# Attention depth first, single column loads and a moved norm in a fused attention and expert kernel

## The diff under test

The three-group `step` goes. Each group now runs through attention on its own (`for g in range(NG)`): statistics, residual and norm of group g, then filters and softmax of group g+1 beside the transposes, logits, top two and routing of group g.

```diff
-            step(1, 0, None)
-            step(2, 1, 0)
-            step(3, 2, 1)
+            for g in range(NG):                       # VectorE
+                stats2(g)
+                ...
+                if g + 1 < NG:
+                    weights_low(2 * g + 2)
+                scales2(g)
+                residuals(g)
+                if g + 1 < NG:
+                    weights_low(2 * g + 3)
+                inverted3(g)
+                shifts3(g)
+                if g + 1 < NG:
+                    filtered(g + 1)
+                    norm3(g, BY_ACT, TG)
+                    largest(g + 1)
+                    ...
+                    spread(g + 1)
+                    top2(g)
+                    for r in range(NB - 1):
+                        if g + 1 == BATCHES[r][1]:
+                            route(r)
```

ScalarE and TensorE follow the same order. In TensorE's, most filler products go or shrink:

```diff
-WAIT_START, WAIT_RED, WAIT_ATTENTION, WAIT_OF, WAIT_Z, WAIT_COUNTS = 100, 16, 36, 20, 16, 34
+WAIT_START, WAIT_STATS, WAIT_RED, WAIT_ATTENTION, WAIT_OF, WAIT_SUMS = 100, 30, 6, 12, 4, 8
+            for g in range(NG):                       # TensorE
+                tokens_out(g)
+                if g + 1 < NG:
+                    biases(g + 1)
+                    transform(g + 1, 0)
+                    transform(g + 1, 1)
+                    projections(g + 1)
+                    keep_busy(WAIT_STATS, pb[1])
+                    turn3(g, 0, turned3[0])
+                    scores(g + 1)
+                    turn3(g, 1, turned3[1])
+                    keep_busy(WAIT_RED, pb[3])
+                    ...
+                    logits(g, route_)
+                    attention(g + 1)
+                    turned_of(g + 1)
+                    spectra_out(g + 1)
+                    keep_busy(WAIT_SUMS, pb[3])
```

The norm after the residual (`norm3`) of a group is five tiles on ScalarE (`BY_ACT = 5`) and three on VectorE, where it was eight on ScalarE for all but the last group. The groups of x are loaded without waiting for each other after the first. The split of the expert weights into halves is made in eight pieces, the high half on GpSimd and the low half on VectorE:

```diff
-            nc.gpsimd.tensor_copy(w13h[:], w13[:]).then_inc(s_w13, 1)
-            pool.wait_ge(s_w13, 1)
-            nc.gpsimd.tensor_tensor(w13l[:], w13[:], w13h[:].bitcast(F32), ALU.subtract).then_inc(s_w13, 1)
+            for c in range(SPLITS):                   # GpSimd
+                part = slice(c * E * 2 * F // SPLITS, (c + 1) * E * 2 * F // SPLITS)
+                nc.gpsimd.tensor_copy(w13h[:, part], w13[:, part]).then_inc(s_w13h, 1)
+            def weights_low(c):                       # VectorE
+                part = slice(c * E * 2 * F // SPLITS, (c + 1) * E * 2 * F // SPLITS)
+                dve.wait_ge(s_w13h, c + 1)
+                V.tensor_tensor(w13l[:, part], w13[:, part], w13h[:, part].bitcast(F32), ALU.subtract).then_inc(s_w13l, 1)
```

In the loop, the columns are loaded one a step:

```diff
-            cols = [pe.alloc_register(f"columns_{k}") for k in range(STEP + AHEAD)]
-            def experts_of(turn, n):
-                pe.load(cols[0:n], columns[0:1, bass.ds(turn * STEP, n)])
-                return [pe.snap(r, min_val=0, max_val=(E - 1) * 2 * F) for r in cols[0:n]]
+            cols = [pe.alloc_register(f"columns_{k}") for k in range(STEP)]
+            def next_column(j, k):
+                pe.load(cols[k % STEP:k % STEP + 1], columns[0:1, bass.ds(j, 1)])
+            def products(j, k, last=False):
+                if not (last and k + AHEAD >= END):
+                    gate_up(j + AHEAD, k + AHEAD, column(k + AHEAD))
+                if not (last and k + AHEAD + 1 >= END):
+                    next_column(j + AHEAD + 1, k + AHEAD + 1)
+                down(j, k, column(k))
```

The last turn has seven steps (`END`), not eight, and GpSimd scatters 39 output tiles (`USED`), not 40. GpSimd no longer computes the reciprocal deviations by a power, neither those of the last group's norm nor those of the early tiles; ScalarE's square root and VectorE's reciprocal do it. For the early tiles that is after the loop, as are the norm and the last addition of four tiles that were inside the last turn:

```diff
-            for j in range(LT):
-                if j == POW_AT:
-                    pool.wait_ge(s_var, 1)
-                    nc.gpsimd.tensor_tensor(rz[:, 0:EARLY_TILES], var[:], half[:], ALU.pow).then_inc(s_rz, 1)
+            for j in range(USED):
-            turn_of(TURNS - 1, normed=0, last=True)
+            turn_of(TURNS - 1, last=True)
+            inverted_deviations(0, 0, EARLY_TILES)
             shifts(0, 0, EARLY_TILES)
-            for k in range(ZT, EARLY_TILES):
+            for k in range(EARLY_TILES):
                 added(k)
+            out_deviations(0, 0, EARLY_TILES)         # ScalarE, after the loop
             act.wait_ge(s_cz, 2)
-            norm_out(ZT, EARLY_TILES)
+            norm_out(0, EARLY_TILES)
```

More of the change, by code:

```diff
@@ L66 @@
 LT = BTURNS[NB - 1] * STEP
+USED = 2 * BT[NB - 1] + E - 1
+END = STEP - (LT - USED)
+BY_ACT = 5
+SPLITS = 8
 W = D + 2
@@ L280, in build @@
         s_held = sem("waits_passed")
-        s_x = sem("x_loaded")
+        s_x = [sem(f"x_loaded_{g}") for g in range(NG)]
         s_front = sem("front_weights_loaded")
@@ L396, in build, with by_act, by_vector @@
         out_dram = out.rearrange("(t p) d -> p t d", p=P)
-        N_EXP = 2
         TOP, RT = 11, 11
-        LEAD = 4
-        REC3, POW_AT = 4, 24
+        def by_act(b):
+            return sum(TS if g == NG - 1 else BY_ACT for g in range(b))
+        def by_vector(b):
+            return b * TG - by_act(b)
         EARLY, PREFIX, ROUTED = 3, 9, 11
@@ L583, in norm3 @@
                                          scale=r3[:, t:t + 1]).then_inc(s_xn2, 1)
[L585 to L630, removed]
@@ L641, in silu, with group @@
                 nc.scalar.activation(gate[:, k % 2, :], pb[2 + k % 2][:, 0:F], ACT.Silu).then_inc(s_silu, 1)
-            deviations1(slice(0, TG), 1)
+            def group(g):
+                return slice(g * TG, (g + 1) * TG)
+            deviations1(group(0), 1)
             norm1(0, 0, TG)
-            deviations1(slice(TG, 3 * TG), 2)
-            step(0, None, None)
-            step(1, 0, None)
-            step(2, 1, 0)
-            step(3, 2, 1)
-            step(None, NG - 1, NG - 2)
-            step(None, None, NG - 1)
+            deviations1(group(1), 2)
+            spectrum(0)
+            exponents(0)
+            norm1(1, 0, TS)
+            of_out(0)
+            z_out(0)
+            deviations1(slice(2 * TG, NT), 3)
+            norm1(1, TS, TG)
+            for g in range(NG):
+                if g + 1 == NG:
+                    high(0, 0)
+                    high(1, 1)
+                deviations2(g)
+                if g + 1 < NG:
+                    spectrum(g + 1)
+                deviations3(g)
+                if g + 1 < NG:
+                    norm3(g, 0, BY_ACT)
+                    turned3_out(g, 0)
+                    exponents(g + 1)
+                    turned3_out(g, 1)
+                    of_out(g + 1)
+                    z_out(g + 1)
+                if g + 1 == NG - 1:
+                    act.wait_ge(s_gap, EARLY_TILES // TG)
+                    nc.scalar.activation(e2[:, 0:EARLY_TILES], gap[:, 0:EARLY_TILES], ACT.Exp, scale=-1.0).then_inc(s_e2, 1)
+                if g + 2 < NG:
+                    norm1(g + 2, 0, TG)
+            norm3(NG - 1, 0, TS)
+            silu(0, 0)
+            turned3_out(NG - 1, 0)
+            turned3_out(NG - 1, 1)
             def hidden_out(j, k):
@@ L711, in late_first_rows, with out_deviations @@
                                          scale=wt1[:, k:k + 1]).then_inc(s_zal, 1)
+            def out_deviations(i, first, end):
+                act.wait_ge(s_sumz, i + 1)
+                nc.scalar.activation(sdz[:, first:end], varz[:, first:end], ACT.Sqrt, bias=eps[:],
+                                     scale=1.0 / D).then_inc(s_sdz, 1)
+            out_deviations(0, 0, EARLY_TILES)
             act.wait_ge(s_cz, 2)
-            norm_out(ZT, EARLY_TILES)
+            norm_out(0, EARLY_TILES)
             act.wait_ge(s_wt, 6)
@@ L719, in _ @@
                     late_first_rows(i + 1)
-                act.wait_ge(s_sumz, i + 2)
-                nc.scalar.activation(sdz[:, first:end], varz[:, first:end], ACT.Sqrt, bias=eps[:],
-                                     scale=1.0 / D).then_inc(s_sdz, 1)
+                out_deviations(i + 1, first, end)
                 act.wait_ge(s_cz, 2 * (i + 2))
@@ new lines, in stats2, with scales2 @@
+            def stats2(m):
+                for t in range(TG):
+                    if t % TS == 0:
+                        hold(s_y, SEQS * m + t // TS + 1)
+                    V.bn_stats(st2[:, t, :], y[:, t // TS, t % TS * P:(t % TS + 1) * P]).then_inc(s_st2, 1)
+                dve.wait_ge(s_st2, TG * (m + 1))
+                moments(st2, mean2[:], dif2[:], m2_2[:], sq2[:], var2[:], s_half2, s_sq2, s_var2, m + 1)
+            def scales2(m):
+                dve.wait_ge(s_sd2, m + 1)
+                V.reciprocal(r2[:], sd2[:]).then_inc(s_r2, 1)
+                dve.wait_ge(s_r2, m + 1)
+                V.scalar_tensor_tensor(shift2[:, m * TG:(m + 1) * TG], mean2[:], -0.5, r2[:],
+                                       ALU.mult, ALU.mult)
@@ L840, in x1_of, with norm3 @@
+            def norm3(b, first, end):
+                dve.wait_ge(s_nm3, b + 1)
+                for t in range(first, end):
+                    n = b * TG + t
+                    V.tensor_scalar(xn2[:, n, 0:D], x[:, n, :], r3[:, t:t + 1], nm3[:, t:t + 1], ALU.mult,
+                                    ALU.add).then_inc(s_xn2v, 1)
             def x1_of(m, t):
@@ L894, in filtered @@
```

(150 more changed lines are left out.)

271 lines of the change are left out of this document (68 added, 203 removed).

## What the kernel has to compute

```python
x = L0_attn_query                                  # 8 x 512 x 128, float32
x = x + _layernorm(_L0_attn_ref(_layernorm(x), ...))
x = x + _layernorm(_L0_ffn_ref(_layernorm(x), ...))

# _L0_attn_ref: attention in the frequency domain, 16 heads of 8, the first 64 of 512 frequencies
qkv = query @ w_qkv.T + b_qkv                      # then per head: fft over the sequence, first 64, times a filter
scores = sum(real(q_fft * conj(k_fft)), axis=-1)
attn = softmax(scores over 512 frequencies)        # 64 scores and 448 zeros
out = real(fft(attn * v_fft)) @ w_out.T + b_out

# _L0_ffn_ref: 4096 tokens, 8 experts, the best 2 of each token
logits = x @ router_w
top_vals, top_idx = top_k(logits, 2)
importance = softmax(top_vals)
expert_out = (silu(x @ w1[e]) * (x @ w3[e])) @ w2[e]          # w1, w3: 128 x 256, w2: 256 x 128
out = sum over the token's two experts of importance * expert_out
```

## The kernel as it stood

| what | us |
|---|---|
| median of 3 runs (lowest, highest) | 294.1 (293.2, 304.78) |
| the profiled execution's own time | 293.34 |
| its span | 291.1 |
| TensorE busy | 221.0 |
| VectorE busy | 172.7 |
| ScalarE busy | 171.7 |
| GpSimd busy | 153.9 |

### Its profile

How to read it: one execution, slowest core, us unless ns; L and a number is a source line. 1 busy time by engine, 2 the same in 40 slices (tenths; PEclk the granted TensorE clock), 3 DMA queues, 4 the chain that set the end, 5 groups by cost and what they waited for, 6 DMA issues and landing times.

```text
span 291.1 us, 5846 instructions
## 1 busy us (share of the span) xinstructions
PE 221.0 (76%) x1710; PEld 194.7 (67%) x1711; DVE 172.7 (59%) x695; ACT 171.7 (59%) x517; POOL 153.9 (53%) x149
## 2 busy tenths in 40 slices
PE   8488949999978498898989899898989895800000
PEld 8467739797768387797979788797979794700000
DVE  1654594488988747743434446666757543450685
ACT  0625356495551456676767686676767672761763
POOL 7003930000777776277777777067777778771000
PEclk9899977999999789999999999999999998975555
DMA  7599930000111312544444469423333320115922
GB/s 261 149 361 341 435 169 3 0 3 0 47 54 48 117 49 86 152 132 122 127 127 126 118 128 156 127 72 90 90 90 90 85 87 33 50 54 144 308 73 72
DMA packets 42565, 34.78 MB, mean 119 GB/s; under 512 B 8369, under 2 KB 39089, under 8 KB 42290
## 3 DMA queue, kind: packets, MB, share of 16 engines
q1 hardware_dynamic: 37904, 24.20, 27.3%
q0 software_dynamic: 4352, 8.95, 10.2%
q10 hardware_dynamic: 290, 1.39, 1.2%
HBM read 16.64 MB, written 17.90 MB: 119 GB/s over the span
## 4 chain that ended last, share of the span: by engine, by line
PE 53%; DVE 22%; ACT 6%; issue 6%; POOL 6%; DMA 4%; SPq 0%; POOLq 0%; ACTq 0%; DVEq 0%
PE pair L1359 12%; PE pair L1337 7%; PE pair L1338 6%; PE pair L1339 6%; PE pair L1353 6%; POOL yo L550 5%; PE pair L1211 3%; PE pair L1248 3%; PE pair L1322 3%; DVE mean L749 2%; DMA x<-in_query 2%; DVE st L783 2%; ACT xn L570 2%; DMA yb<-yo 2%; DVE st L762 1%
## 5 line engine op out<-in xcount | busy, mean ns | idle before, releaser
L501 POOL DMA_INDIRECT xg<-xn,slots x64 | 61.9, 968 | 59.0 <-DVE slots L1028 33.7
L1359 PEld LDWEIGHTS pair<-w,hidt 128*128 128x128 f32 x352 | 53.3, 192 | 7.5 <-issue 0.2
L641 ACT ACTIVATE gate<-pair 128x256 f32<-128x256 f32 x88 | 34.1, 388 | 35.5 <-PE pair L1339 35.5
L1359 PE MATMUL pair<-w,hidt 128*128 x352 | 54.2, 277 | 0.0
L1337 PE MATMUL pair<-w13h,xh 128*128 x88 | 42.9, 487 | 14.7 <-DVE xl L927 10.9
L932 DVE TENSOR_TENSOR hid<-pair,gate 128x256 f32<-128x256 f32 x88 | 37.4, 425 | 26.2 <-ACT gate L641 24.4
L927 DVE TENSOR_TENSOR xl<-pair,xh 128x128 fp32r<-128x128 f32 x88 | 25.5, 291 | 33.4 <-ACT xh L637 33.2
L550 POOL DMA_INDIRECT yo<-fill,out_rows x40 | 38.6, 966 | 12.1 <-issue 10.9
L1211 PE MATMUL pair<-ones 128*128 128x128 bf16 x512 | 36.6, 236 | 1.1 <-DVE ones L730 1.1
L1211 PEld LDWEIGHTS pair<-ones 128*128 128x128 bf16 x512 | 34.3, 108 | 2.4 <-issue 1.0
L1339 PE MATMUL pair<-w13h,xl 128*128 x88 | 35.3, 401 | 0.0
(11 more groups left out here) (157 smaller groups left out, 364.6 us busy)
## 6 DMA issues: line engine op xcount, KB each, us to landing
xe<-xg SPq DMA_DIRECT2D x22, 256.0 KB
xg<-zero SPq DMA_DIRECT2D x6, 512.0 KB, 12.5
yg<-ye SPq DMA_DIRECT2D x12, 256.0 KB, 2.6
xg<-fill SPq DMA_DIRECT2D x1, 2600.0 KB, 19.6
x<-in_query SPq DMA_DIRECT2D x4, 512.0 KB, 3.8
w<-in_w SPq DMA_DIRECT2D x1, 2048.0 KB, 8.4
out_x<-x SPq DMA_DIRECT2D x7, 256.0 KB, 4.3
w<-in_w SPq DMA_DIRECT2D x1, 1024.0 KB, 11.3
```

What stands on the lines that cost most here:

```text
L501: pool.indirect_dma_start(out=xg[r], out_offset=bass.IndirectOffsetOnAxis(ap=slots[:, i, k:k + 1], axis=0), in_=xn2[:, k, 0:W if r == NB - ...
L641: nc.scalar.activation(gate[:, k % 2, :], pb[2 + k % 2][:, 0:F], ACT.Silu).then_inc(s_silu, 1)
L1359: ins = T.matmul(pb[6 + k % 2][:, 0:D], hidt[:, k % 2, c * P:(c + 1) * P], w2[:, bass.ds(col + c * D, D)], start=(c == 0), stop=(c == FC - 1))
```

## Forecast, written ahead of the run

The prediction took GpSimd's unbroken work from the second batch's gather (189.95 to 262.06 us) to set the loop's end. It summed 294.1 + 8 - 6.5 - 4.4 - 1.3 = 289.9 us and said 289 us, range 280 to 299.

## Measured

The kernel now needs 2.0% more time.

The changed kernel takes 300.07 us (median of four runs, 297.73 to 300.69). Its ratio to the kernel before is 1.0204, with a 95% interval of 1.0107 to 1.0301: slower, though the interval leaves open whether by more than 2%.

A forecast was written before the change was run, and what follows sets the result against it.

The forecast's parts named there:

- the sum for the attention stages: First stats to last shift: some 5 us saved in the first group, 13 us more in all over the average of 19.
- 8 us of loss: Before the expert loop: the attention stages make the loop start about 8 us later.
- the turn starts: Expert loop: one hidden load per step makes a turn 1.1 to 1.4 us shorter; five starts count, 6 to 7 us.
- the power and one scatter: GpSimd's chain from the second batch's gather: both leave it, 4.4 us less.
- a table load: Tail: one table load less, 1.3 us saved.
- The way to be slower that was named: Every loop step stalls at a fixed cost per load, attention loses 14 us: 305 us; slower by over 2% had 0.17.

## Review

### Why the prediction was wrong

The prediction was 289 us, 1.7% faster, within a range of 280 to 299 us. The changed kernel took 300.07 us, 2.0% slower than before (1.0107 to 1.0301), just outside that range.

**The main cause.** The change took away nearly half of the filler matmuls (512 became 274), and TensorE lost its clock in the attention stages, while more of VectorE's chain came to wait for TensorE: for the softmax's result, which TensorE transposes (the turned attention), it waited 1.0 us before and 8.5 us after. The attention stages are timed here from VectorE's first statistics of the attention output, the first stats, to the last shift of the norm before the experts, and the expert loop from its first down product on. The granted clock from the first stats to the last shift fell from 0.93 to 0.71. With filler put back, most of it into the idle gaps, and nothing else changed, the clock there was 0.94 and the kernel took 291.45 us instead of 300.07, a span of 289.2 us instead of 298.2. All of these 9.0 us came before the first down product.

The step that failed is the sum for the attention stages: it had no term for the filler that was taken away. It priced VectorE's chain with TensorE's products at the durations of the kernel before, and those were for the most part durations at 2.4 GHz. With the clock kept, the measured time is within 2.5 us of the forecast, and some of that is luck, as two errors work against each other: up to the first down product 8 us of loss were forecast and 7.0 measured, and for the turn starts 6.5 us of gain were forecast and 3.5 measured.

How far the same cut in filler harms the old order stays open. With the old order and about as little filler the kernel took 302.01 us (ratio 1.0178, 0.9996 to 1.0359), with another loss in its first group; its third group took no longer at a clock of 0.65 than at 1.00.

**The second cause, which was forecast.** The new attention part costs more than it saves, with the clock kept too. With the old attention part put back as a whole, and loop and tail as changed, the kernel took 284.04 us; against the run with the clock kept that is 6.7 us of span. The prediction gave 13 us more between the first stats and the last shift and 5 us less before them. With the clock kept it was 80.2 us against 69.2 before, 11.0 us more, and the first stats came 4.5 us earlier (27.64 instead of 32.16). In the changed kernel as timed it was 15.6 us more and only 2.4 us earlier. What VectorE waits for in the new order with the clock kept is 5.4 us for exponents, behind the norm and a table load on ScalarE, 4.9 us for products back to tokens, part of it behind filler, and 3.7 us for the turned attention. That these waits are the cost of the order was read from the trace; no run took them away one by one. Two pieces of VectorE's new work look free. With the subtractions back on GpSimd the chain from stats to shift became only 0.2 us shorter a group (8.34 instead of 8.56 us), and the whole slower, 297.66 us. After the three tiles of the norm (0.85 us a group) VectorE still waited for the scores, 1.5 us over the three groups; that was read from the trace, and no run moved these tiles back alone.

**From the last shift to the loop.** The prediction counted no change. It was 8.3 us and became 11.3 us, as the transposes and logits there ran at the low clock (logits 3.4 us instead of 1.95). A table load also moved ahead of the logits. With the clock kept, and the table load where the change put it, it was 8.8 us.

**The turn starts.** The prediction said that loading eleven registers at a turn start stalls TensorE, and that one load a step is hidden. Both hold: the gap of 1.17 us is gone, and a steady turn went from 13.1 to 12.05 us, 1.05 us, a little under the forecast of 1.1 to 1.4. What is left over eight plain steps of 1.46 us (11.7 us) is some 0.35 us a turn, in two or three steps of 1.5 to 1.6 us. How much of the gain reaches the end was over-sized: 6 to 7 us were forecast, and from the first down product to the first gather of the second batch it was 3.4 us less (80.3 to 76.9). With single loads alone the kernel took 291.89 us (0.9918, 0.9877 to 0.9959), with 3.8 us won on that path. Five starts of 1.05 us make 5.2 us, and two things gave part of that back. The first step ran at the low clock (its four down products took 0.90 us instead of 0.60). And VectorE's routing of the last batch made TensorE late by 0.8 us at 138.90 (2.23 us from step to step); in the kernel before, the same routing ran beside the stall of a turn start, at 121.2 to 123.3 us.

**GpSimd and the tail.** Forecast were 4.4 us less for the power and one scatter, and 1.3 us for a table load. Measured were 4.3 us (72.4 to 68.1) and 1.4 us (28.7 to 27.4). That GpSimd sets the end of the loop was right.

**The way to be slower that was named.** The prediction feared a fixed cost of each load, in every step, together with 14 us lost in the attention stages. The loss came in about that size, 16.2 us up to the first down product, but its cause was not named; the fixed cost did not show, as steps went from 1.46 to 1.47 us.

**The sum.** 291.1 us of span, less 2.4 us to the first stats, plus 15.6 us in the stretch, plus 3.0 us to the loop, less 3.4, 4.3 and 1.4 us, is 298.2 us. The forecast had, in the same order, -5, +13, 0, -6.5, -4.4 and -1.3. The errors of the first three (8.2 us) are the clock's: with it kept these three were -4.5, +11.0 and +0.5. The remaining 3.1 us are the turn starts.

### What to carry to other kernels

Before removing filler or real work from TensorE, look at how long it will idle in the new order and price the products behind each gap at both levels of the clock: here gaps of 3 to 4 us a group went with 16 logit products that took 3.5 us instead of 1.95, and the lost clock cost 9 us in all. Filler pays only in a gap: 30 filler products ahead of a product that was ready cost 2.8 us in one group, and a first try with filler so placed gained only 1.1 us of span, where a second with less of it there and more in the gaps gained 9.0. When a large rewrite joins several changes, put back the largest one alone: loop and tail alone were worth 3.4%, and the new attention part with its cut filler took all of it away.

### What the runs showed of the hardware

Where VectorE set the pace, TensorE's clock didn't matter: with the old order and less filler, the third group took 17.27 us at a clock of 0.65 and 17.21 us at 1.00. In the first group of the same execution, where VectorE waited 3.9 us for TensorE at a clock of 0.65, it did: some 3 us by estimate.

GpSimd's operations in SBUF held small VectorE operations: one of 0.22 us took 7.86 us beside a GpSimd subtraction of 8.82 us, one of 0.27 us took 3.55 us beside a copy of 3.60 us, and with the same subtraction made in eight pieces several VectorE operations of 0.17 us took 1.2 to 1.3 us each. Splitting it in pieces didn't free VectorE.

A load of eleven registers at a turn start made its step 2.5 to 2.9 us long where others take 1.46, while a load of one register between products left steps of 1.47 us.
